# Two layers on one core: reweighing chain moved to GpSimd, and orders of work changed in both layers

### What does this kernel compute?

```python
# layer 1
xn = layernorm(x)
x = x + linear_attention(xn) + moe(xn)   # phi(q)phi(k) with running sums, num / max(den, 1e-6);
                                         # moe: 8 experts, top 2 by router, plus a shared squared-relu MLP
# layer 2
xn = layernorm(x)
probs = softmax(q_chunk @ k[:end].T * Dh**-0.5)          # chunks of 64 queries
stim = probs.sum(-1)
out, _ = fhn_dynamics(stim, a, b, dt)                    # two explicit steps, clipped to +-3
probs = probs * (0.5 + 0.5 * sigmoid(out))
probs = probs / (probs.sum(-1) + 1e-8)
x = x + (probs @ v) @ W_out.T + sigmoid(xr @ W_r) * (relu(xk @ W_k)**2 @ W_v)
```

### What was edited?

Layer 2: of the 25 small steps of the reweighing, three reciprocals and one product stay on VectorE (at fixed places, behind row maxima 14, 17, 33 and 34), the rest goes to GpSimd, which also issues the next gather behind them. The two tanh move to units (1, 8) and (2, 6), the transpose of `y` to (3, 4), its copy to (3, 6), its projection to (3, 8).

Layer 1: the prefix products go into bank W7 and between the second and third feed-forward product, and `slots` between the second and third square. ScalarE makes the four masked copies of the keys (`sheets_of_k`) behind the copies of scores, values and keys of the pass. TensorE does the state products of sheet 0 ahead of the transpose of `y`, and the second pair of query/key products ahead of the transpose of sheet 0; VectorE rotates them ahead of `y_out(b, 0)`.

```diff
# GpSimd, layer 2
+            def fhn_stimulus(b):
+                pool.wait_ge(fhn_den, b.at(1, 1 - L2))
+                nc.gpsimd.tensor_tensor(f0, yb[b.p][:, :, :, DH], rden[:, :, :], ALU.mult).then_inc(fhn_stim, 1)
+                pool.wait_ge(fhn_stim, b.at(1, 1 - L2))
+                nc.gpsimd.tensor_scalar(f1, f0, 1e-6, None, ALU.max).then_inc(fhn_floor, 1)
+            def fhn_two_steps(b):
+                pool.wait_ge(fhn_scale, b.at(1, 1 - L2))
+                nc.gpsimd.tensor_tensor(f2, f0, f6, ALU.mult).then_inc(fhn_step, 1)
+                pool.wait_ge(fhn_gate, b.at(1, 1 - L2))
+                nc.gpsimd.tensor_scalar(f4, f3, 0.45, 0.55, ALU.mult, ALU.add).then_inc(fhn_step, 1)
+                fhn_last(b, 2)
+                nc.gpsimd.tensor_tensor(f2, f2, f4, ALU.mult).then_inc(fhn_step, 1)
...
+                fhn_last(b, 15)
+                nc.gpsimd.tensor_tensor(f2, f5, f1, ALU.mult).then_inc(fhn_resp, 1)
+            def fhn_weights(b):
+                pool.wait_ge(fhn_sig, b.at(1, 1 - L2))
+                nc.gpsimd.tensor_scalar(f4, f3, 0.25, 0.75, ALU.mult, ALU.add).then_inc(fhn_step, 1)
+                fhn_last(b, 16)
+                nc.gpsimd.tensor_tensor(f5, f0, f4, ALU.mult).then_inc(fhn_resp, 1)
+                pool.wait_ge(fhn_resp, b.at(2, 2 - 2 * L2))
+                nc.gpsimd.tensor_scalar(f5, f5, 1e-8, None, ALU.add).then_inc(fhn_sum, 1)
+                nc.gpsimd.tensor_tensor(f4, f4, rden[:, :, :], ALU.mult).then_inc(fhn_weight, 1)
...
                 if within(b):
                     shift_rows(b, 1)
+                if within(b + -1):
+                    fhn_stimulus(b + -1)
                 if within(b + 2):
                     ln_root(b + 2)
+                if within(b + -1):
+                    fhn_two_steps(b + -1)
+                if within(b + -1):
+                    fhn_weights(b + -1)
+                if within(b + 1):
+                    shift_rows(b + 1, 0)
                 if within(b + 3):
                     gather(b + 3)
-                if within(b + 1):
-                    shift_rows(b + 1, 0)
# ScalarE, layer 1
                 evac_oT(b, 1)
-                if not last:
-                    sheets_of_k(b + 1)
                 evac_s(b, 3)
...
                     evac_ktok(b + 1)
+                    sheets_of_k(b + 1)
                     exp_router(b + 1)
# ScalarE, layer 2
-                        if at == (2, 0) and before_:
+                        if at == (1, 8) and before_:
                             tanh_gate(b + -1)
...
-                        if at == (3, 2) and before_:
+                        if at == (2, 6) and before_:
                             tanh_resp(b + -1)
-                        if at == (3, 9) and before_:
+                        if at == (3, 6) and before_:
                             evac_yT(b + -1)
# VectorE, layer 1 (slots reads W7 instead of W6)
                 cut(b, 2)
                 if not first:
                     residual(b + -1)
+                if not last:
+                    rotate(b + 1, 1)
                 y_out(b, 0)
                 if not last:
-                    rotate(b + 1, 1)
                     feature(b + 1)
...
                 for k in range(NB):
+                    if k == 2 and not last:
+                        slots(b + 1)
                     square_h(b, k)
-                if not last:
-                    slots(b + 1)
# VectorE, layer 2 (reweigh_stim, reweigh_steps and the old reweigh go)
+            def reweigh_den(b):
                 dve.wait_ge(y_sb, b.at(SHEETS, SHEETS))
+                nc.vector.reciprocal(rden[:, :, :], yb[b.p][:, :, :, DH]).then_inc(fhn_den, 1)
+            def reweigh_scale(b):
+                dve.wait_ge(fhn_floor, b.at(1, 1 - L2))
+                nc.vector.reciprocal(fhn[6][:, :, :], fhn[1][:, :, :]).then_inc(fhn_scale, 1)
+            def reweigh_inverse(b):
+                dve.wait_ge(fhn_sum, b.at(1, 1 - L2))
+                nc.vector.reciprocal(fhn[7][:, :, :], fhn[5][:, :, :]).then_inc(fhn_inv, 1)
+            def reweigh(b):
+                dve.wait_ge(fhn_inv, b.at(2, 1 - 2 * L2))
+                dve.wait_ge(fhn_weight, b.at(1, 1 - L2))
+                nc.vector.tensor_tensor(fhn[7][:, :, :], fhn[7][:, :, :], fhn[4][:, :, :], ALU.mult).then_inc(fhn_inv, 1)
+                dve.wait_ge(fhn_inv, b.at(2, 2 - 2 * L2))
                 nc.vector.tensor_tensor(y[:, :, :, :], yb[b.p][:, :, :, 0:DH],
...
                     if m == 14 and before_:
                         y_out(b + -1, 3, (b + -1).p)
+                        reweigh_den(b + -1)
+                    if m == 17 and before_:
+                        reweigh_scale(b + -1)
+                    if m == 33 and before_:
+                        reweigh_inverse(b + -1)
+                    if m == 34 and before_:
+                        reweigh(b + -1)
...
-                maxes_to(17)
-                if before_:
-                    reweigh_stim(b + -1, steps_done, maxes)
-                maxes_to(22)
-                if before_:
-                    reweigh_steps(b + -1, steps_done, maxes)
-                maxes_to(36)
-                if before_:
-                    reweigh(b + -1, steps_done, maxes)
# TensorE, layer 1 (attend is split: attend_wide holds the state products, attend_narrow the rest)
             def prefix(n):
                 pe.wait_ge(picked, n.at(1, 1))
-                if early(n, 1):
-                    pe.wait_ge(ktok_sb, n.at(1, 1))
-                else:
-                    pe.wait_ge(h_relu, n.at(NB, 0))
+                if not early(n, 1):
+                    pe.wait_ge(y_sb, n.at(SHEETS, -1))
...
-                        ins = pe.matmul(W6[:, j * E:(j + 1) * E], before[:, m, :], pickb[:, i, :],
+                        ins = pe.matmul(W7[:, j * E:(j + 1) * E], before[:, m, :], pickb[:, i, :],
...
                 scores(b, 1)
+                attend_wide(b, 0)
                 if not first:
                     turn_y(b + -1, last)
-                attend(b, 0)
+                attend_narrow(b, 0)
                 if not last:
                     project_qk(b + 1, 0)
                 scores(b, 2)
                 if not first:
                     project_out(b + -1)
-                turn_oT(b, 0)
                 if not last:
                     project_qk(b + 1, 1)
+                turn_oT(b, 0)
                 attend(b, 1)
...
                 for k in range(NB):
+                    if k == 2 and not last:
+                        prefix(b + 1)
                     shared_fc(b, k, last)
-                if not last:
-                    prefix(b + 1)
# TensorE, layer 2
-                        if where == (3, 7) and before_:
+                        if where == (3, 4) and before_:
                             turn_y2(b + -1)
-                        if where == (3, 9) and before_:
+                        if where == (3, 8) and before_:
                             project_out2(b + -1)
```

More of the change, by code:

```diff
@@ L278, in build @@
         fhn_step, fhn_stim, fhn_gate, fhn_resp, fhn_sig = (sem(s) for s in ("fhn_step", "fhn_stim", "fhn_gate", "fhn_resp", "fhn_sig"))
+        fhn_den, fhn_floor, fhn_scale, fhn_sum, fhn_weight, fhn_inv = (
+            sem(s) for s in ("fhn_den", "fhn_floor", "fhn_scale", "fhn_sum", "fhn_weight", "fhn_inv"))
         proj2_ps, out_ready, out_stored = sem("proj2_ps"), sem("out_ready"), [sem(f"out_stored{p}") for p in range(2)]
@@ L567, in gather, with fhn_last @@
                                                  bass.IndirectOffsetOnAxis(ap=idx[n.p][:, k:k + 1], axis=0)).then_inc(gathered[n.p], 16)
+            FS = 16
+            a_, dt_ = abd[:, 0:1], abd[:, 2:3]
+            f0, f1, f2, f3, f4, f5, f6, f7 = [f[:, :, :] for f in fhn]
+            def fhn_last(b, k):
+                pool.wait_ge(fhn_step, b.at(FS, k - FS * L2))
+            def fhn_stimulus(b):
[3 more added lines that the diff above has]
+                nc.gpsimd.tensor_scalar(f1, f0, 1e-6, None, ALU.max).then_inc(fhn_floor, 1)
@@ new lines, in fhn_two_steps @@
+            def fhn_two_steps(b):
[5 more added lines that the diff above has]
+                nc.gpsimd.tensor_tensor(f2, f2, f4, ALU.mult).then_inc(fhn_step, 1)
+                fhn_last(b, 3)
+                pool.wait_ge(setup2, 10)
+                nc.gpsimd.tensor_scalar(f3, f2, dt_, None, ALU.mult).then_inc(fhn_step, 1)
+                fhn_last(b, 4)
+                nc.gpsimd.tensor_scalar(f4, f3, a_, alpha[:, 0:1], ALU.add, ALU.mult).then_inc(fhn_step, 1)
+                fhn_last(b, 5)
+                nc.gpsimd.tensor_scalar(f4, f4, rdamp[:, 0:1], -3.0, ALU.mult, ALU.max).then_inc(fhn_step, 1)
+                fhn_last(b, 6)
+                nc.gpsimd.tensor_scalar(f4, f4, 3.0, None, ALU.min)
+                nc.gpsimd.tensor_scalar(f3, f3, -3.0, 3.0, ALU.max, ALU.min).then_inc(fhn_step, 1)
+                fhn_last(b, 7)
```

(56 more changed lines are left out.)

### What does the profiler show before the change?

One profiled execution on the slowest core, in us unless ns is written; L12 is line 12 of the kernel. 1 busy time (PEld: TensorE's weight loads), 2 busy tenths in 40 slices (PEclk: granted clock), 3 DMA queues, 4 the chain that ended last, 5 costly groups with the idle time before them and its releaser, 6 DMA issues.

```text
span 1996.5 us, 37631 instructions
## 1 busy us (share of the span) xinstructions
PE 1635.1 (82%) x13600; PEld 1046.8 (52%) x13600; DVE 1252.2 (63%) x3037; ACT 844.3 (42%) x1597; POOL 607.3 (30%) x775
## 2 busy tenths in 40 slices
PE   2688888888888599999447778898989888898895
PEld 1466656656666499999313333344434444344342
DVE  1676676676666444444355667777677777767763
ACT  1243343443433133333113445555555555455563
POOL 1466456546545211211322012222122222112000
PEclk9799999999999799999756888888786999879897
DMA  3011011011100266666234342223342333443300
GB/s 87 22 38 45 28 36 45 29 33 36 41 28 27 83 208 209 210 213 208 82 88 76 72 86 61 65 59 81 81 86 56 73 74 68 80 83 81 70 8 11
DMA packets 118047, 153.25 MB, mean 77 GB/s; under 512 B 30004, under 2 KB 82356, under 8 KB 113204
## 3 DMA queue, kind: packets, MB, share of 16 engines
q1 hardware_dynamic: 102920, 119.73, 24.9%
q0 software_dynamic: 14976, 31.49, 5.3%
HBM read 109.53 MB, written 41.62 MB: 76 GB/s over the span
## 4 chain that ended last, share of the span: by engine, by line
PE 51%; DVE 26%; ACT 7%; DMA 7%; issue 5%; POOL 2%; SPq 2%; POOLq 0%; DVEq 0%; ACTq 0%
PE bank L1586 6%; PE bank L1577 6%; DVE nmax L1140 6%; PE bank L1461 6%; PE bank L1632 5%; DMA KT<-parts_d 4%; PE bank L1657 4%; PE bank L1508 3%; PE bank L1410 2%; PE bank L1475 2%; DVE rope L1125 2%; ACT P L754 2%; PE bank L1366 2%; PE bank L1704 2%; DVE hT L966 1%
## 5 line engine op out<-in xcount | busy, mean ns | idle before, releaser
L1140 DVE TENSOR_REDUCE nmax<-bank 128x1 f32<-128x512 f32 (+3 forms) x704 | 434.9, 632 | 231.0 <-PE bank L1632 228.5
L754 ACT ACTIVATE P<-bank 128x512 f32<-128x512 f32 x640 | 375.8, 600 | 388.8 <-PE bank L1657 387.0
L1632 PE MATMUL bank<-KT,QT 76*128 76x512 bf16 (+3 forms) x1024 | 287.0, 342 | 127.4 <-DVE nmax L1140 79.2
L1657 PE MATMUL bank<-QT,KT 78*128 78x512 bf16 (+3 forms) x1024 | 274.8, 333 | 5.8 <-ACT P L754 3.1
L1632 PEld LDWEIGHTS bank<-KT,QT 76*128 76x128 bf16 x1024 | 91.5, 105 | 313.5 <-DVE nmax L1140 192.8
L523 POOL TENSOR_TENSOR P<-P,early_w 128x512 f32<-128x512 f32 x128 | 159.7, 1271 | 225.0 <-ACT P L666 224.3
L1461 PE MATMUL bank<-P,V 128*32 128x512 f32 (+3 forms) x2048 | 224.2, 515 | 0.0
L1086 DVE TENSOR_TENSOR hT<-hr 128x512 f32<-128x512 f32 x144 | 99.5, 692 | 108.1 <-ACT hr L723 108.1
L723 ACT ACTIVATE hr<-bank 128x512 f32<-128x512 f32 x144 | 86.0, 598 | 166.3 <-PE bank L1577 166.3
L531 POOL DMA_INDIRECT xs_d<-xn,idx x128 | 133.4, 1042 | 32.5 <-issue 32.4
L1586 PEld LDWEIGHTS bank<-P,hT 128*128 128x128 f32 x1152 | 139.8, 192 | 3.7
(11 more groups left out here) (205 smaller groups left out, 2612.0 us busy)
## 6 DMA issues: line engine op xcount, KB each, us to landing
P<-in_fc SPq DMA_DIRECT2D x72, 256.0 KB, 2.7
P<-in_proj SPq DMA_DIRECT2D x72, 256.0 KB, 2.9
QT<-parts_d SPq DMA_DIRECT2D x96, 192.0 KB
parts_d<-parts SPq DMA_DIRECT2D x32, 384.0 KB, 2.7
P<-xs_d SPq DMA_DIRECT2D x72, 128.0 KB, 2.2
ys_d<-P POOLq DMA_DIRECT2D x72, 128.0 KB, 2.8
KT<-parts_d SPq DMA_DIRECT2D x64, 128.0 KB
KT<-parts_d SPq DMA_DIRECT2D x32, 192.0 KB
```

The costliest lines, as they stand in the source:

```text
L754: nc.scalar.activation(P[s % 2][:, u, :], bank[k % 2][:, :], ACT.Exp, scale=float(DH) ** -0.5).then_inc(s_sb, 1)
L1140: nc.vector.tensor_reduce(nmax[:, j, h:h + nh], bank[2 + k % 2][:, 0:nh * w].rearrange("p (h w) -> p h w", h=nh), AX.X, ALU.max, negate=Tr ...
L1632: ins = pe.matmul(bank[2 + k % 2][:, i * w:(i + 1) * w], QT[n.p][0:MROWS, h, j * 128:(j + 1) * 128], KT[n.p][0:MROWS, h, 0:w], start=True, ...
L1657: ins = pe.matmul(bank[k % 2][:, c:c + n], KT[b.p][0:SROWS, h, 128 * kb:128 * kb + 128], QT[b.p][0:SROWS, h, 128 * kb:T], start=True, stop ...
```

### What were the times without the change?

| | |
|---|---|
| time, median of 3 runs | 2001.8 us (1990.28 to 2004.42) |
| profiled execution's own time, span | 1998.17 us, 1996.5 us |
| mean granted clock of TensorE | 0.885 |
| busy: PE, PEld | 1635.1 us (82%), 1046.8 us (52%) |
| busy: DVE, ACT, POOL | 1252.2 us (63%), 844.3 us (42%), 607.3 us (30%) |
| chain that ended last | PE 51%, DVE 26%, ACT 7%, DMA 7%, issue 5% |

### Did it help?

Slower: a run takes 3.2% more time than it did.

| | before | after |
|---|---|---|
| median of 10 runs each on one chip | 2002.7 us | 2065.5 us |
| ratio, 95% interval | 1 | 1.0325 [1.0289, 1.036] |
| profiled execution's own time, span | 1998.17 us, 1996.5 us | 2058.91 us, 2057.2 us |
| mean granted clock of TensorE | 0.885 | 0.868 |
| layer 1 and tiles: start to the first product of layer 2 that feeds a row maximum | 1016.3 us | 1013.2 us |

The account below looks back on a forecast made before the run. It took VectorE as the limit at layer 1's pass end, and TensorE and VectorE waiting in turn in layer 2. Gains of 30 and 40 us from 2002 gave 1932 us; it said 1938, range 1890 to 1985.

Parts of the forecast that it names:

- the term of 40 us for layer 2: Layer 2: 2 us a pass from waits for row maxima plus 0.5 us from the earlier turn of y, times 16.
- a gain of 30 us: Layer 1: at most 3.0 us a pass from reordered products and key copies, taken as 2 us for each of 15 passes.
- 2 us a pass from the waits for row maxima: Layer 2: some 21 small steps leave VectorE, 4.7 us a pass, and lie where about half of TensorE's waits are.
- The earlier turn of y: Layer 2: transposing y earlier in the pass was to gain 0.5 us a pass.
- GpSimd's speed: Layer 2: a 128x64 step on GpSimd takes 0.33 us, 0.41 with its semaphore, fifteen about 6 us, by interpolation.
- the way to slower: Layer 2: GpSimd steps of 0.8 us delay the second tanh, ScalarE stalls 5 us a pass, about 2025 us; slower 0.04.
- 1.8 us a pass from waits for y and for the residual: Layer 1, mid-pass: ready products fill TensorE's waits before the transposes of y and sheet 0; most of 1.8 us goes.
- 1.2 us from ScalarE's key copies moved last: Layer 1, end of pass: state products start earlier, gaining 1.2 of 2.56 us; layer norm and transposes remain in between.
- The prefix move: Layer 1: counted as nothing, since TensorE leaves a gap before the prefix either way and VectorE does the same work.

### Why was the prediction wrong?

Forecast were 1938 us (1890 to 1985); the time was 2065, outside the range and on the other side. The step that failed is the term of 40 us for layer 2: it took TensorE's waits for VectorE as the limit and put the transfers between passes at nothing, and there the time was lost. In layer 1 a gain of 30 us was taken without what stands behind it in VectorE's program.

**The main cause: layer 2 is held by a loop through memory, which the change made longer.** Each pass's projections are stored, loaded again as keys and queries of a later batch, and the first product of the next pass waits for them. After, TensorE waits for these loads in every pass, 7.5 us, where it waited 3.2 us in half of the passes; in all 135.2 us in place of 47.2. In passes that wait it takes 18.2 us in place of 15.4 from the store to the first product that has its keys, and the mean pass grew from 59.3 to 63.05 us. Layer 2 as a whole went from 980 to 1044 us.

- *The gathers.* The change puts GpSimd's gathers behind its new chain, where they run beside the store and the key loads. Their landing went from 2.6 to 5.6 us in the median. With the gathers alone moved, in the kernel before, the time was 2028.7 us beside 1994.1, and the wait for keys rose from 47 to 72 us. With the gathers moved up into gaps of GpSimd's chain, in the changed kernel, the time fell from 2065.5 to 2040.7 us. The forecast did not price this move at all. The Trainium skill ("DMA: Bandwidth & Descriptors", section "Issuing engines are not separate DMA queues") says that transfers started by different engines run on the same 16 DMA engines and interleave; the traces agree, 2.6 to 5.6 us for the gathers.
- *The order of the loads.* The loads of the second half of the keys go out while the first half, which TensorE waits for, is landing. They wait for the ended pass's last scores, and these now come earlier relative to the store: the second half goes out 10.7 us behind it in place of 12.4. With the second half made to wait for the first, the change took 2042.3 us, 23 less. With the gathers issued ahead of GpSimd's chain and the last reciprocal and the turn of y put back to the end of the pass, the same edit was worth 32 us, and the time from store to first product fell from 16.5 to 14.8 us. The kernel before was not run with it, so what the change alone added here is not separated.
- *The end.* From the last store to the end it is 132.0 us in place of 123.2. The last reweighing runs alone there, and TensorE waits 13.2 us for it in place of 9.5; the other 5 us were not taken apart.

**"2 us a pass from the waits for row maxima" (32 us) was the wrong term.** The forecast read 79.2 us of waits of TensorE for row maxima and took a share of them, while the same row's 47.2 us of waits for keys showed the loop. Before, loop and engines ended about together (about every other pass waited for its keys). With 14 of the 25 reweighing steps left out of the kernel before, and nothing put elsewhere, it took 1981.8 us beside 2005.5: of the 42 us less of VectorE's work some 16 to 24 came out, and the wait for keys rose by 25. That is what the relief of these 14 steps was worth there. In the change the wait for row maxima fell by 14 us, the one for keys rose by 88. The earlier turn of y, 0.5 us a pass in the forecast, did shorten VectorE's wait for the output projection's product (29.3 to 7.7 us), but that was not what bound.

**GpSimd's speed was right, and the way to slower that was named was not the one.** The forecast gave a step 0.41 us and fifteen steps 6 us. Its stretch of fifteen became seventeen steps on GpSimd, which took 7.2 us in one pass, 0.43 each. The second tanh waited 0.66 us a pass; the way to slower had 5, for steps of 0.8 us. Its 2025 us does not come out of its own terms: 5 us in each of 16 passes are 80, and with layer 1's 30 us kept that is 2052. The measured time lies above both, from transfers that it did not think of.

**Layer 1: the waits went as forecast, and another took their place.** In layer 1 the forecast counted 1.8 us a pass from waits for y and for the residual and 1.2 us from ScalarE's key copies moved last. TensorE's waits for y and for the residual fell from 26.3 to 2.8 us in all, and ScalarE's value copy came 4.6 us earlier in one pass (432.14 to 427.57 us). But the copy of the router's logits stands on VectorE behind the layer norm of the batch after, which now waits longer for GpSimd's root (1.82 us in place of 0.34 in one pass) and runs beside masks of GpSimd, 2.98 us in place of 1.11. TensorE's wait for logits grew from 27.2 to 49.9 us, and layer 1 gained 3 us. The forecast saw that the layer norm remained between, and counted 1.2 us of 2.56 all the same, without asking when its input comes. With the logits' copy ahead of the layer norm the kernel took 1999.1 us, 66 less: layer 1 had more in it than the 30 us forecast, behind one place in VectorE's order. It is more than the wait for logits because TensorE's clock rose as well: over layer 1's passes, 62.6 us shorter, the same 5833 products took 448.7 us at a granted clock of 0.99 in place of 477.2 at 0.93. The same swap in the kernel before was not run. With the gathers moved up as well it took 1966.0 us, 1.6% under the kernel before; that lies in the forecast's range, but by two edits that the forecast did not have. The prefix move was near neutral, as forecast (TensorE's wait there went from 24.0 to 18.5 us).

**Not the cause:** the new place of the last reciprocal and of the turn of y. With these put back to the end of the pass, the time was 2061.7 us.

**Open:** with the last reciprocal and the turn of y put back, the gathers ahead of GpSimd's chain and the second half held back, the time is 2034.6 us, still 1.5% above the kernel before. Its profiled execution is 39 us longer: 10 us lie ahead of the second store of projections, 18.5 from there to the last store, 10.5 behind it. TensorE still waits for the keys in every pass looked at, and from the landing to the next store it takes 45.8 us, though VectorE has less to do; with the 14 steps simply left out it was 43.4. TensorE's clock may be a part of that difference: from 980 us on the same 5376 products took 840.2 us at a mean granted clock of 0.82, against 807.0 at 0.85 with the steps left out, which is 2 us a pass. How it falls shows in one pass after: from 1454 to 1460 us TensorE was busy for 3.51 of 6 us, and from 1460 to 1469 the granted clock was 0.50, the lower level of 1.2 GHz. No run isolated it. Between the kernel before and the change it does not account for layer 2's 64 us: there these products took 836.4 us (clock 0.83) and 826.9 (0.81).

### What carries over to other kernels?

Where a pass's result goes out to memory and comes back as the input of a later pass, measure that loop first (store to landing, landing to the next store) and compare it with the busiest engine; work taken off an engine gives little beyond the point where the loop ends last (here 16 to 24 us came of 42). When work is put onto the engine that issues transfers, ask where its transfers then fall: here late gathers cost 34 us by themselves, and holding back loads that were not needed yet gave 23 (12 between the profiled executions). A wait removed ahead of an in-order engine pays only as far as the next thing in that engine's program has its input, and swapping two entries of VectorE's program was worth 66 us here, about 28 of them because TensorE's products ran at a higher granted clock once it no longer waited.

### What did the runs show of the hardware?

- Delaying transfers made the kernel faster: with the second half's loads held until the first had landed, the time fell from 2065.5 to 2042.3 us.
- A wait of TensorE cost more than its own length: in layer 1, 5833 products took 477.2 us at a mean granted clock of 0.93, and 448.7 at 0.99 with a wait of 50 us in all taken out. The group right behind that wait took 433 ns a product and then 296.
- Gathers beside the store and key loads took 5.6 us each to land in the median and up to 13.1, against 2.6 and 3.8 apart from them.
- Four operations of VectorE with two scalars took 2.98 us beside two masks on GpSimd (2.48 us), and 1.11 us when the masks came behind them.
- GpSimd did a 128x64 float32 product in 0.32 us, where VectorE needed 0.225 us.
